# Two tables of their own for the last two experts, pair additions between the last scalings, and the last expert in two groups of slots

### What is the reference?

```python
capacity = max(MIN_CAPACITY, int(CAP_FACTOR * N * TOP_K / E))     # 640, N = 2048, E = 8
logits = xf @ w_g.T
top_logits, top_idx = jax.lax.top_k(logits, TOP_K)
router_probs = jax.nn.softmax(top_logits, axis=-1)
...
valid = rank < capacity
probs_masked = router_probs * valid.astype(router_probs.dtype)
...
buf = jnp.zeros((E, capacity, C), dtype=xf.dtype).at[top_idx, rank_c].add(contrib)
h = jnp.einsum('ecd,edf->ecf', buf, c_fc)
h = jnp.square(jax.nn.relu(h))
expert_out = jnp.einsum('ecf,efd->ecd', h, c_proj)
gathered = expert_out[top_idx, rank_c]
out = jnp.sum(gathered * probs_masked[..., None], axis=1)
...
x = x + _L0_ffn_ref(_layernorm(x, axis=-1), ...)
```

### Which lines change?

Experts 6 and 7 each write into a one-row table of their own (`own0`, `own1`), and `pairs` holds experts 0 to 5 alone, so its loads wait for those only. The loads of `own0` follow when expert 6 has landed. One more table is cleared at the start. The additions of `pairs` move in between the last scalings: part 0 around the last scaling of expert 6, parts 1 to 3 among those of expert 7. The hidden layer of expert 7 is computed in two groups of 320 slots: the four blocks of the first group ahead of the outputs of expert 6, the first output tile of expert 7, then the four blocks of the second group, and the other four output tiles. The four banks of `wide` and four halves of `h_relu` hold one such block each. All sums and products keep their operands.

```diff
 CLEAR = TOP_K * N // P * C
+OWN = 2
+SHARED = EXPERTS - OWN
 LAST = EXPERTS - 1
...
     pair_lanes = pairs.rearrange("(k p n) c -> p k (n c)", k=TOP_K, p=P)
-    last = nc.dram_tensor("last", (N, C), f32, kind="Internal").ap()
-    last_lanes = last.rearrange("(p n) c -> p (n c)", p=P)
+    own = [nc.dram_tensor(f"own{k}", (N, C), f32, kind="Internal").ap() for k in range(OWN)]
+    own_lanes = [table.rearrange("(p n) c -> p (n c)", p=P) for table in own]
     pair_flat = pairs.rearrange("(p r) c -> p (r c)", p=P)
...
         x1 = sb("x1", [P, SEQS * TT, C])
-        last_in = sb("last_in", [P, SEQS * TT, C])
+        own_in = [sb(f"own_in{k}", [P, SEQS * TT, C]) for k in range(OWN)]
         over = sb("over", [P, ST])
...
         HALF = CAP // 2
+        PART_RELU = [h_relu[:, k // 2, k % 2 * HALF:(k % 2 + 1) * HALF] for k in range(4)]
         HP = [wide[:, 0:2, 0:HALF], wide[:, 2:4, 0:HALF]]
...
             "seen_ready ids_ready slot_ready sent0_even sent0_odd sent1_even sent1_odd "
-            "xe0 xe1 w1_0 w1_1 w2_0 w2_1 xeT_ps xhi_ready xlo_ready w1hi_ready w1lo_ready h_ps relu_done hsq_done ye_ps y_out landed_even landed_odd landed_last over_ready tagged cleared pair0 pair1 pair2 pair3 last0 last1 last2 last3 first_sum pair_sum total stored"
+            "xe0 xe1 w1_0 w1_1 w2_0 w2_1 xeT_ps xhi_ready xlo_ready w1hi_ready w1lo_ready h_ps relu_done hsq_done ye_ps y_out landed_even landed_odd landed_own0 landed_own1 over_ready tagged cleared pair0 pair1 pair2 pair3 own0_0 own0_1 own0_2 own0_3 own1_0 own1_1 own1_2 own1_3 first_sum pair_sum seven_sum total stored"
         ).split():
...
             return n >= k
+        def part_free(n):
+            return LAST * FT + (n - 3 if n >= FT else n // 2 - 1)
...
-            for a in range(0, N // P * C, ST * C):
-                z = min(N // P * C, a + ST * C)
-                sp.dma_start(last_lanes[:, a:z], zero_rows[:, :, :].rearrange("p n c -> p (n c)")[:, 0:z - a]).then_inc(S["cleared"], 16)
+            for k in range(OWN):
+                for a in range(0, N // P * C, ST * C):
+                    z = min(N // P * C, a + ST * C)
+                    sp.dma_start(own_lanes[k][:, a:z], zero_rows[:, :, :].rearrange("p n c -> p (n c)")[:, 0:z - a]).then_inc(S["cleared"], 16)
...
-            sp.wait_ge(landed[0], EXPERTS // 2 * ST * 16)
-            sp.wait_ge(landed[1], (EXPERTS // 2 - 1) * ST * 16)
+            for b in range(2):
+                sp.wait_ge(landed[b], SHARED // 2 * ST * 16)
             for g in range(4):
...
                              pair_lanes[:, :, g * PART * C:(g + 1) * PART * C]).then_inc(S[f"pair{g}"], 16)
-            sp.wait_ge(S["landed_last"], ST * 16)
-            for g in range(4):
-                sp.dma_start(last_in[:, g * PART:(g + 1) * PART, :].rearrange("p n c -> p (n c)"),
-                             last_lanes[:, g * PART * C:(g + 1) * PART * C]).then_inc(S[f"last{g}"], 16)
+            for k in range(OWN):
+                sp.wait_ge(S[f"landed_own{k}"], ST * 16)
+                for g in range(4):
+                    sp.dma_start(own_in[k][:, g * PART:(g + 1) * PART, :].rearrange("p n c -> p (n c)"),
+                                 own_lanes[k][:, g * PART * C:(g + 1) * PART * C]).then_inc(S[f"own{k}_{g}"], 16)
             for g in range(4):
...
-            pool.wait_ge(S["cleared"], (-(-CLEAR // (ST * C)) + -(-N // P // ST)) * 16)
+            pool.wait_ge(S["cleared"], (-(-CLEAR // (ST * C)) + OWN * -(-N // P // ST)) * 16)
...
                 pool.wait_ge(S["y_out"], e * ST + j + 1)
-                table, signal = (pairs, landed[b]) if e < LAST else (last, S["landed_last"])
+                table, signal = (pairs, landed[b]) if e < SHARED else (own[e - SHARED], S[f"landed_own{e - SHARED}"])
                 nc.gpsimd.indirect_dma_start(
...
+            def rectify_part(n):
+                act.wait_ge(S["h_ps"], LAST * FT + n + 1)
+                act.wait_ge(S["hsq_done"], part_free(n))
+                nc.scalar.activation(PART_RELU[n % 4], wide[:, n % 4, 0:HALF], ACT.Relu).then_inc(S["relu_done"], 1)
             def step(s, b, o):
...
                     round_x(s + 1, o, 0)
-                if within(s, EXPERTS):
+                if within(s, LAST):
                     rectify(s, b, 0)
...
                     round_x(s + 1, o, 1)
-                if within(s, EXPERTS):
+                if within(s, LAST):
                     rectify(s, b, 2)
                     rectify(s, b, 3)
+                if s == LAST:
+                    for n in range(2 * FT):
+                        rectify_part(n)
                 if within(s + 2, EXPERTS):
...
+            def first_sum(g):
+                part = slice(g * PART, (g + 1) * PART)
+                dve.wait_ge(S[f"pair{g}"], 16)
+                nc.vector.tensor_tensor(x1[:, part, :], x1[:, part, :], pair_in[:, 0, part, :], ALU.add).then_inc(S["first_sum"], 1)
+            def second_sum(g):
+                part = slice(g * PART, (g + 1) * PART)
+                dve.wait_ge(S["first_sum"], g + 1)
+                nc.vector.tensor_tensor(x1[:, part, :], x1[:, part, :], pair_in[:, 1, part, :], ALU.add).then_inc(S["pair_sum"], 1)
+            def own_sum(k, g):
+                part = slice(g * PART, (g + 1) * PART)
+                before_it, sum_ready = (S["pair_sum"], S["seven_sum"]) if k == 0 else (S["seven_sum"], S["total"])
+                dve.wait_ge(before_it, g + 1)
+                dve.wait_ge(S[f"own{k}_{g}"], 16)
+                nc.vector.tensor_tensor(x1[:, part, :], x1[:, part, :], own_in[k][:, part, :], ALU.add).then_inc(sum_ready, 1)
+            def square_part(b, n):
+                i, f = divmod(n, FT)
+                part = slice(i * HALF, (i + 1) * HALF)
+                dve.wait_ge(S["relu_done"], LAST * FT + n + 1)
+                nc.vector.tensor_tensor(h[:, b, f, part], PART_RELU[n % 4], PART_RELU[n % 4],
+                                        ALU.mult).then_inc(S["hsq_done"], 1)
             def tag(e, b):
...
                     dve.wait_ge(landed[b], landed_before(e, b))
-                if e < LAST:
+                if e < SHARED:
                     nc.vector.tensor_copy(tags[:, b, :, :].bitcast(i32), xe[:, b, :, C:ROW].bitcast(i32)).then_inc(S["tagged"], 1)
...
                     nc.vector.tensor_copy(tags[:, b, :, 0], xe[:, b, :, C])
-                    dve.wait_ge(S["over_ready"], 1)
+                    dve.wait_ge(S["over_ready"], e - SHARED + 1)
                     nc.vector.tensor_tensor(tags[:, b, :, 1].bitcast(i32), xe[:, b, :, C + 1].bitcast(i32), over[:, :],
...
                     rest_w1(s + 2, b)
+                if s + 1 == LAST:
+                    square_part(o, 0)
+                    square_part(o, 1)
+                    square_part(o, 2)
                 if within(s, EXPERTS):
...
                     rest_x(s + 2, b, 0)
-                if within(s + 1, EXPERTS):
+                if within(s + 1, LAST):
                     square(s + 1, o, 0)
+                if s + 1 == LAST:
+                    square_part(o, 3)
                 if within(s, EXPERTS):
                     scale_y(s, b, 3)
+                if s == LAST - 1:
+                    first_sum(0)
+                if within(s, EXPERTS):
                     scale_y(s, b, 4)
-                if within(s + 1, EXPERTS):
+                if s == LAST - 1:
+                    second_sum(0)
+                if within(s + 1, LAST):
                     square(s + 1, o, 1)
...
                     rest_x(s + 2, b, 1)
-            steps(step, EXPERTS)
-            def first_sum(g):
-                part = slice(g * PART, (g + 1) * PART)
-                dve.wait_ge(S[f"pair{g}"], 16)
-                nc.vector.tensor_tensor(x1[:, part, :], x1[:, part, :], pair_in[:, 0, part, :], ALU.add).then_inc(S["first_sum"], 1)
-            def second_sum(g):
-                part = slice(g * PART, (g + 1) * PART)
-                dve.wait_ge(S["first_sum"], g + 1)
-                nc.vector.tensor_tensor(x1[:, part, :], x1[:, part, :], pair_in[:, 1, part, :], ALU.add).then_inc(S["pair_sum"], 1)
-            def last_sum(g):
-                part = slice(g * PART, (g + 1) * PART)
-                dve.wait_ge(S["pair_sum"], g + 1)
-                dve.wait_ge(S[f"last{g}"], 16)
-                nc.vector.tensor_tensor(x1[:, part, :], x1[:, part, :], last_in[:, part, :], ALU.add).then_inc(S["total"], 1)
-            for g in range(4):
-                first_sum(g)
-                second_sum(g)
-            for g in range(4):
-                last_sum(g)
+            for s in range(-2, LAST):
+                step(s, s % 2, 1 - s % 2)
+            b = LAST % 2
+            scale_y(LAST, b, 0)
+            first_sum(1)
+            for n in range(FT, 2 * FT):
+                square_part(b, n)
+            scale_y(LAST, b, 1)
+            second_sum(1)
+            scale_y(LAST, b, 2)
+            first_sum(2)
+            scale_y(LAST, b, 3)
```

(35 more changed lines are left out.)

### What does the profiler show before the change?

One profiled execution on the slowest core, in us unless ns is written; L12 is line 12 of the kernel. 1 busy time (PEld: TensorE's weight loads), 2 busy tenths in 40 slices (PEclk: granted clock), 3 DMA queues, 4 the chain that ended last, 5 costly groups with the idle time before them and its releaser, 6 DMA issues.

```text
span 231.6 us, 3797 instructions
## 1 busy us (share of the span) xinstructions
PE 185.0 (80%) x1167; PEld 162.3 (70%) x1167; DVE 170.2 (74%) x504; ACT 117.9 (51%) x297; POOL 112.7 (49%) x122
## 2 busy tenths in 40 slices
PE   7859897988979797978943896999999999997100
PEld 5448785867858585857742785989999899997000
DVE  4688898999999999999844404785676675754553
ACT  5667597949587795855154105633733724411000
POOL 7004170528668393938564730073474563666500
PEclk9977999999999999996785599999999999999855
DMA  4899991000000000000001124261551642201967
GB/s 104 251 251 186 207 388 43 0 0 27 23 26 14 23 23 13 23 26 23 23 26 37 47 67 109 76 177 33 180 165 40 184 107 94 85 28 43 325 199 228
DMA packets 26547, 22.72 MB, mean 98 GB/s; under 512 B 2432, under 2 KB 21776, under 8 KB 26528
## 3 DMA queue, kind: packets, MB, share of 16 engines
q1 hardware_dynamic: 24224, 18.25, 29.9%
q0 software_dynamic: 2304, 4.24, 5.6%
HBM read 11.39 MB, written 11.61 MB: 99 GB/s over the span
## 4 chain that ended last, share of the span: by engine, by line
PE 30%; DVE 30%; DMA 15%; issue 11%; ACT 9%; POOL 2%; POOLq 1%; SPq 0%; ACTq 0%; DVEq 0%
PE bank L1164 11%; DMA xe<-slots 9%; DVE state L704 9%; PE wide L1152 8%; DVE wide L691 5%; PE bank L995 3%; DVE qs L712 2%; PE bank L1139 2%; POOL slots L330 2%; DVE zg_ls L654 2%; DMA last<-y,tags 2%; DMA last_in<-last 2%; PE bank L996 2%; DVE ln_st L731 1%; DVE v_lo L669 1%
## 5 line engine op out<-in xcount | busy, mean ns | idle before, releaser
L363 POOL DMA_INDIRECT pairs<-y,tags x35 | 35.1, 1004 | 40.8 <-DVE y L904 34.7
L330 POOL DMA_INDIRECT slots<-rows,slot x32 | 31.8, 993 | 31.9 <-DVE slot L805 20.7
L309 POOL TENSOR_TENSOR qs<-state,qT 128x512 f32<-128x512 f32 x24 | 30.8, 1283 | 29.1 <-DVE state L704 28.2
L704 DVE TENSOR_TENSOR_SCAN state<-decay,wide 128x512 f32<-128x512 f32 x32 | 38.8, 1211 | 0.1
L1164 PE MATMUL bank<-w,h 128*128 128x128 f32 x320 | 37.1, 276 | 1.7 <-issue 1.7
L1164 PEld LDWEIGHTS bank<-w,h 128*128 128x128 f32 x320 | 36.6, 192 | 1.9 <-issue 1.9
L1036 PE MATMUL wide<-qs,pick 128*128 128x256 f32 x128 | 33.4, 396 | 0.0
L879 DVE TENSOR_TENSOR h<-h_relu 128x640 f32<-128x640 f32 x32 | 26.4, 824 | 4.1 <-ACT h_relu L585 3.6
L1036 PEld LDWEIGHTS wide<-qs,pick 128*128 128x128 f32 x128 | 24.6, 199 | 6.1 <-issue 3.3
L585 ACT ACTIVATE h_relu<-wide 128x640 f32<-128x640 f32 x32 | 22.3, 706 | 10.7 <-PE wide L1152 7.3
L904 DVE TENSOR_SCALAR y<-bank,tags 128x128 f32<-128x128 f32 x40 | 13.4, 349 | 18.8 <-PE bank L1164 18.8
(11 more groups left out here) (141 smaller groups left out, 387.0 us busy)
## 6 DMA issues: line engine op xcount, KB each, us to landing
slots<-empty_rows SPq DMA_DIRECT2D x8, 325.0 KB, 9.6
xe<-slots SPq DMA_DIRECT2D x8, 325.0 KB, 3.5
w<-L_ffn_c_fc SPq DMA_DIRECT2D x8, 256.0 KB, 4.3
w<-L_ffn_c_proj SPq DMA_DIRECT2D x8, 256.0 KB, 3.9
pair_in<-pairs SPq DMA_DIRECT2D x4, 512.0 KB, 5.9
pairs<-zero_rows SPq DMA_DIRECT2D x6, 320.0 KB, 8.1
last_in<-last SPq DMA_DIRECT2D x4, 256.0 KB, 3.9
out<-x SPq DMA_DIRECT2D x4, 256.0 KB, 2.7
```

Source lines behind the costliest of these rows:

```text
L309: nc.gpsimd.tensor_tensor(qs[:, j % 2, :].rearrange("p (e t) -> p e t", e=2), state[:, j % 2, :].rearrange("p (e t) -> p e t", e=2), qT[:, ...
L330: nc.gpsimd.indirect_dma_start(out=slots, out_offset=bass.IndirectOffsetOnAxis(ap=slot[:, q, t, c:c + 1].bitcast(u32), axis=0), in_=rows[: ...
L363: nc.gpsimd.indirect_dma_start(out=table, out_offset=bass.IndirectOffsetOnAxis(ap=tags[:, b, j, 1:2].bitcast(u32), axis=0), in_=y[:, b, j, ...
L704: nc.vector.tensor_tensor_scan(state[:, j % 2, :], decay[:, b, :], VE[j % 2], 0.0, ALU.mult, ALU.add).then_inc(S["scan_done"], 1)
```

### How fast was the old version?

| | before |
|---|---|
| median of 3 runs | 233.85 us (233.83 to 235.0) |
| the profiled execution's own time | 233.31 us, its span 231.6 us |
| TensorE busy | 185.0 us (80%) |
| VectorE busy | 170.2 us (74%) |
| GpSimd busy | 112.7 us (49%) |
| DMA busy, mean over the span | 98 GB/s, 22.72 MB |
| scatter of experts 0 to 6 (L363) | x35, 1004 ns each |
| scaling (L904), 128x128 | x40, 349 ns each |
| square (L879), 128x640 | x32, 824 ns each |
| rectify (L585), 128x640 | x32, 706 ns each |
| load of `pair_in`, 512 KB | x4, 5.9 us to landing |
| load of `last_in`, 256 KB | x4, 3.9 us to landing |

### What happened to the run time?

The kernel now needs 1.2% less time.

The changed kernel took 231.95 us (median of 4 runs, 229.95 to 234.62) against 234.01 us; the ratio is 0.988, with a 95% interval of 0.9835 to 0.9924. Both ratios have it faster, by 1 to 2%.

The account below looks back on a forecast made before the run. The tail was taken as bound by a chain from the last expert's matmuls and squares through GpSimd scatters, landing, table load, additions and stores; 0.4 us earlier scatter plus 2.0 us shorter landing gave -2.4 us, 231.4 us, range 229.8 to 233.3.

Parts of the forecast that it names:

- the undisturbed landing: Last scatter at the tail's end: lands in 1.3 instead of 3.3 us after issue, 2.0 us gained.
- the first part of the pair table: First pair addition on VectorE: loads start about 203.4, first part ready near 207.6, VectorE stalls about 1.2 us.
- TensorE's wait of 1.70 us for the last expert's squares: Ahead of the last expert's outputs: the 1.70 us wait goes, but the early output is given back to VectorE.
- the last scatter start 0.4 us earlier: GpSimd's scatters of the last expert: the last starts at about 217.1 against 217.57, 0.4 us gained.
- a second scaling that comes late: VectorE, gapless for 8.0 us, ends the second scaling near 212.5; GpSimd starts its scatter 0.77 us later.
- the loads of expert 6's table would be over before the last scatter: Own-table loads of expert 6 start near 212.5 and finish before the last scatter, which then lands in 1.3 us.
- the chain behind the landing: From the last scatter's landing to the end (last table's load, four additions, stores): stays as it is.
- The sum, -2.4 us: Whole kernel: 0.4 us from the earlier last scatter and 2.0 us from its landing, giving 231.4 us.

Follow-up runs that it names:

- the second timing: The whole change, unaltered, timed again beside the follow-up kernels against the kernel before: 230.9 us (6 runs), ratio 0.9827 (0.9783 to 0.9872).

### Why was the prediction right, and which of its steps were off?

The tail is counted here in us from the start of the first scatter of expert 6 to the end, each time from one profiled execution; it fell from 27.32 to 24.78 us, by 2.54. The main cause of the gain is that the loads of the pair table (2 MB) no longer run while the last expert's scatters land. Giving the last two experts tables of their own lets these loads start when expert 5 has landed. With the tables alone the last scatter started when it did before (13.43 against 13.29 us into the tail) and landed 1.29 us after its issue instead of 3.29; the kernel took 232.31 us against 234.29 us, a ratio of 0.9915 (0.9884 to 0.9946). With one more wait, which sent the same loads when expert 6 had landed, the landing took 4.32 us and the ratio was 1.0028 (0.9992 to 1.0065). So the gain of the tables hangs on when the loads run, and the tables without that bring none. In the 1.95 us behind the issue of the last scatter the DMA engines were busy throughout in the kernel before (share 1.06 and 1.07); in the changed kernel their share was 0.28 and then 0.09 up to the landing. The Trainium skill, page "DMA: Bandwidth & Descriptors", section "Issuing engines are not separate DMA queues", states that DMAs started by different engines run on the same 16 DMA engines and interleave. The trace agrees that a scatter from GpSimd does not pass by the loads from SyncE: the landing came 9.26 and 9.29 us after the start of the pair loads in two kernels whose last scatters started 1.38 us apart in the tail.

How large a part this is depends on the measure. It is 1.83 of the 2.54 us of the tail, but timed side by side the tables brought 0.85% and the whole change 1.73%, so half; there the two groups of slots and the moved additions together brought the other half, and which of the two did was not settled.

Point by point:

- The prediction had the undisturbed landing at 1.3 us and this as worth 2.0 us. It measured 1.28 us in the changed kernel, and with the tables alone the tail fell by 27.32 - 25.49 = 1.83 us. Right.
- It had the first part of the pair table reach VectorE after a stall of 1.2 us. The stall was 1.46 us, and the addition began 3.42 us after the first scatter of expert 6; the forecast 207.6 was 3.3 us after it. Right.
- It had TensorE's wait of 1.70 us for the last expert's squares go. It did not: 1.54 us of it was left, ahead of the last three output tiles, as three additions and the stall for the first pair load stood ahead of the second half of the squares.
- It had the last scatter start 0.4 us earlier, with VectorE busy without a gap and GpSimd waiting for the second scaling. It started 0.67 us earlier (12.62 against 13.29), and 0.4 us later (13.71) in another profiled execution of the changed kernel. The sum came out near, but not by that mechanism, and in that it was lucky. GpSimd ran through all ten scatters with pauses of 0.30 or 0.31 us; before, it had paused once for 1.14 us, ahead of the last expert's first scatter. From the first scatter to the last the pauses fell from 3.56 to 2.74 us in sum, and the scatters between took 9.88 us instead of 9.73, as single ones took up to 1.30 us, and up to 2.16 us in the other execution, where the prediction had reckoned with 0.98 us each.
- It put the smallness of this gain down to VectorE's additions, through a second scaling that comes late. The runs do not show that path. With the additions back behind the last scaling TensorE waited 0.16 us for the squares and not 1.54, and the last scatter started 11.94 us into the tail and not 12.62, but GpSimd did not pause for more than 0.32 us in either, and the first nine scatters' own time (9.18 against 9.88 us) accounts for the difference. The end came only 0.29 us earlier in the profile, and the times (231.59 against 230.9 us, ratios 0.9869 and 0.9827 with intervals that overlap) leave open whether the moved additions help or cost.
- It said that the loads of expert 6's table would be over before the last scatter. They were not: the third part's addition waited for its load until 219.05, behind the scatter's start at 217.34, and yet the landing took 1.28 us. 1 MB of loads begun 3.8 us ahead of the scatter did not hold it up; begun 3.2 us ahead, with the additions put back, it landed after 1.70 us. 2 MB begun 5.0 us ahead did hold it up (3.29 us).
- It had the chain behind the landing stay as it was. From landing to end it was 9.76 us before and 9.5 us after. Right.
- The sum, -2.4 us, stands against -2.54 us in the tail and 1.2% and 1.7% (2.8 and 4.1 us of 234) in the two ratios. The second ratio is more than the tail explains, and what the rest is was not settled. The tails are of one execution each, and in the second timing single executions of the kernel before lay between 232.5 and 237.39 us.

The two groups alone gave 0.9963 (0.9931 to 0.9996): they start the last scatter 1.38 us earlier, but it then lands behind the loads, 4.16 us after its issue, and the tail is 0.66 us shorter. On top of the tables they take 1.00 us off the tail (25.49 to 24.49); the times do not tell these two amounts apart. The moved additions without the groups took the gain of the tables away (1.0028, 0.9993 to 1.0062; last scatter at 15.12 us). There they stand ahead of the last expert's squares while TensorE waits for these, 2.77 us instead of 1.70, and GpSimd pauses for 1.54 us instead of 1.14; the last expert's first scatter starts later by 1.09 us. That makes 1.09 of the 1.69 us by which the last scatter is late, and longer scatters make the rest. With the groups the same additions fall where half of the squares are done already, GpSimd never runs out of scaled tiles, and that loss is not seen.

### What carries over to other kernels?

Where the landing of a small transfer ends the chain, look at which large ones started in the microseconds before it, and count the landing from their start as well as from its own: here a table that lets a bulk load go 9 us earlier took 1.83 us off the tail, and an earlier start of the small transfer alone, by 1.38 us, took off 0.66 us. Work moved in ahead of what another engine waits for costs what reaches the engine that paces the chain: the same additions cost 1.7 us of the tail ahead of whole squares, where GpSimd had run out of scaled tiles, and nothing to be seen ahead of half ones, where TensorE waited 1.54 us and GpSimd still had tiles to scatter.

### What did the runs show of the hardware?

Some scatters took longer on GpSimd while VectorE was at work. Two scatters of the first profiled execution of the changed kernel (timeline):

```profile
212.52 1.69 DVE L920 TENSOR_TENSOR h<-h_relu 128x320 f32<-128x320 f32 x4
212.90 2.16 POOL L372 DMA_INDIRECT own<-y,tags  x1 [0.30 <-issue]
...
215.37 0.98 POOL L372 DMA_INDIRECT own<-y,tags  x1 [0.30 <-issue]
```

The scatter that ran beside the four half squares, a scaling and an addition took 2.16 us, the next one 0.98 us. All scatters of more than 1.2 us in the tails ran beside VectorE instructions that read two operands from SBUF; but others beside additions or squares took 0.98 to 1.06 us, so that overlap alone does not set it. The Trainium skill, page "SBUF — State Buffer", section "Who interferes with whom", states that a VectorE instruction with two SBUF inputs contends with a GpSimd instruction that reads SBUF. The long scatters fit that and the short ones beside additions do not show it; which part of a scatter is held up was not tried.
